# An attention layer of 4,096 queries: finishing work laid with the queries on the partitions, queries prepared two chunks ahead, and the last chunk's row sums on VectorE

**Trace summary.** The page is one execution under the profiler, slowest core; times in us unless marked ns, Lnnn a source line. Parts: engine busy times, 40 slices in busy tenths (PEclk is TensorE's granted clock), DMA queues, the critical chain, the costliest instruction groups (busy, mean ns, idle before and its releaser), DMA issues. The chain is left out here.

```text
span 3096.5 us, 40466 instructions
## 1 busy us (share of the span) xinstructions
PE 2851.9 (92%) x12588; PEld 1802.9 (58%) x12588; DVE 2460.0 (79%) x3676; ACT 1720.7 (56%) x1852; POOL 1671.7 (54%) x1046
## 2 busy tenths in 40 slices
PE   8999999999999998989998779898989999989885
PEld 6788777887787776768876444343434443434321
DVE  6888987888888978778887988697979797968631
ACT  5676666666665665657664024554454555445553
POOL 4445555654654443445543116666666666666775
PEclk9999999999999999999999779999999999999987
DMA  9999998999997876879996448788887878777774
GB/s 366 343 342 349 338 344 314 346 334 335 355 341 279 316 290 223 284 246 358 352 335 226 121 139 214 194 214 197 204 207 197 213 201 209 198 200 200 169 172 100
DMA packets 173399, 802.49 MB, mean 259 GB/s; under 512 B 18241, under 2 KB 23745, under 8 KB 107713
## 3 DMA queue, kind: packets, MB, share of 16 engines
q1 hardware_dynamic: 139296, 681.63, 61.6%
q0 software_dynamic: 32256, 117.45, 19.6%
q10 hardware_dynamic: 1696, 1.58, 0.2%
HBM read 674.77 MB, written 2.10 MB: 219 GB/s over the span
## 5 line engine op out<-in xcount | busy, mean ns | idle before, releaser
L550 DVE TENSOR_TENSOR adj_lo<-raw,adj_hi 128x2048 fp32r<-128x2048 f32 x512 | 1200.2, 2363 | 247.6 <-ACT adj_hi L370 240.9
L370 ACT ACTIVATE adj_hi<-raw 128x2048 fp32r<-128x2048 f32 x512 | 978.4, 1916 | 491.6 <-DMA raw<-adj_t_dram 338.1
L1008 ACT ACTIVATE E<-psum 128x512 f32<-128x512 f32 x1024 | 575.5, 595 | 579.9 <-PE psum L1117 433.0
L939 POOL TENSOR_TENSOR E_pair<-E 128x1024 f32<-128x1024 f32 x240 | 598.6, 2494 | 304.1 <-DMA E_sum<-E_pair 131.0
L1255 DVE CUSTOM_DVE_ANT_0 masked<-psum,mask_q 128x512 bf16<-128x512 f32 x896 | 570.7, 685 | 110.5 <-PE psum L1075 106.8
L450 PE MATMUL psum<-adj_hi,x_hi 128*128 128x512 f32 x2048 | 587.3, 409 | 37.9 <-POOL x_lo L333 18.5
L1117 PE MATMUL psum<-QB,K 98*128 98x512 f32 x1024 | 583.4, 604 | 0.0
L457 PE MATMUL psum<-adj_lo,x_hi 128*128 128x512 f32 x2048 | 556.5, 394 | 15.8 <-DVE adj_lo L550 15.6
L453 PE MATMUL psum<-adj_hi,x_lo 128*128 128x512 f32 x2048 | 557.7, 395 | 3.5 <-issue 3.5
L1115 PE MATMUL psum<-mask_t,ident_b 128*128 128x512 bf16 x1024 | 413.0, 403 | 68.7 <-ACT E L1008 68.2
L450 PEld LDWEIGHTS psum<-adj_hi,x_hi 128*128 128x128 f32 x2048 | 385.1, 191 | 150.3 <-issue 40.2
(11 more groups left out here) (149 smaller groups left out, 2044.3 us busy)
## 6 DMA issues: line engine op xcount, KB each, us to landing
raw<-adj_t_dram SPq DMA_DIRECT2D x448, 1024.0 KB, 7.1
E_sum<-E_pair POOLq DMA_DIRECT2D x224, 512.0 KB, 5.2
raw<-adj_dram SPq DMA_DIRECT2D x64, 1024.0 KB, 6.9
raw_q<-adj_dram SPq DMA_DIRECT2D x128, 512.0 KB, 5.0
raw_t<-adj_t_dram SPq DMA_DIRECT2D x128, 512.0 KB, 4.5
K<-E SPq DMA_DIRECT2D x96, 64.0 KB, 2.0
out_dram<-y SPq DMA_DIRECT2D x8, 256.0 KB, 2.5
w_sb<-weights_dram ACTq DMA_DIRECT2D x1, 960.0 KB, 8.5
```

What stands on the lines that cost most here:

```text
L370: act.activation(adj_hi[:, slot, :], raw[:, slot, :], ACT.Copy, **sums)\
L550: nc.vector.tensor_tensor(adj_lo[:, slot, :], raw[:, slot, :], adj_hi[:, slot, :].bitcast(F32), ALU.subtract)\
L939: pool.tensor_tensor((E_pair if q else E_sum)[:, part_], E[:, q % 2, part_], E[:, 2 + q % 2, part_], ALU.add).then_inc(pair_added, 1)
L1008: act.activation(E[:, exp_slot(t), h * CHUNK:(h + 1) * CHUNK], bank(h % 2), ACT.Exp)\
```

**Starting point.**

| | before |
|---|---|
| time, median of 3 runs | 3095.25 us (3093.72 to 3107.9) |
| profiled execution | 3098.43 us, span 3096.5 us |
| TensorE / VectorE busy share | 92% / 79% |
| ScalarE / GpSimd busy share | 56% / 54% |
| TensorE, VectorE busy in 2560 to 2720 us | 150.73, 130.56 of 160 us |
| GpSimd pair sum E_pair, 128x1024 | 240 times, 2494 ns |
| exp, 128x512 | 1024 times, 595 ns |
| ScalarE waited for E_pair, 2900 to 3096 us | 33.0 us |

**Computes.**

```python
q = (x @ Wq + bq).reshape(n, H, C)            # n 4096, H 4 heads, C 32
k = (x @ Wk + bk).reshape(n, H, C)
v = (x @ Wv + bv).reshape(n, H, C)
attn = jnp.einsum('nhc,mhc->hnm', q, k) / np.float32(np.sqrt(C))
mask = adj == 0.0
neg = jnp.where(mask[None], -jnp.inf, attn)
m = jnp.max(neg, axis=-1, keepdims=True)
e = jnp.where(mask[None], 0.0, jnp.exp(neg - jnp.where(all_inf, 0.0, m)))
denom = jnp.sum(e, axis=-1, keepdims=True)
alpha = e / jnp.where(denom == 0.0, 1.0, denom)
out = jnp.einsum('hnm,mhc->hnc', alpha, v)
out = jnp.transpose(out, (1, 2, 0)).reshape(n, C * H)
x_r = x @ Ws + bs
beta = jax.nn.sigmoid(jnp.concatenate([out, x_r, out - x_r], axis=-1) @ Wb)
return beta * x_r + (1.0 - beta) * out
```

**Modification.**

- x is turned once per chunk in the first phase and written back over V; xc, xt and their copies go. A "rest" step turns it back for the residual.
- Queries lie in three buffers of one tile Q and are made two chunks ahead, in steps 15 to 21; QA, QB and the copy between them go. The side scores start in step 0. Row maxima go through their own bank and are copied by ScalarE.
- Denominators, gate and mix have the queries on the partitions. The denominators come from 32 products with one column each (E as the stationary operand) where there were 8 of 512 columns; the gate from 8 products with 1 or 4 columns where there were two of 512. The reciprocal is of 128x16 elements.
- In the last chunk VectorE adds each tile of exponentials into E_sum (two additions of 128x1024 a tile); GpSimd and the adding DMAs have no part in it.
- The chunk loop is unrolled on all engines; the 15 constants are loaded one a tile.

```diff
-        QA = sb("QA", [P, HEADS, CHUNK], F32R)
-        QB = sb("QB", [P, HEADS, CHUNK], F32R)
+        Q = sb("Q", [P, 3, HEADS, CHUNK], F32R)
...
+        XR_AT, GATE_AT, TURN_AT, REST_AT, NORM_AT, STORE_AT = 6, 7, 8, 10, 14, 18
+        QUERY_AT = (15, 17, 19, 21)
...
+            room = [4 if t % 2 == 0 else 5 for t in range(NT)]
...
-                for c in range(NC):
+                for c in range(NC - 1):
                     for q in range(PAIRS):
...
                 def count(c, part):
...
-                    for h in range(HEADS):
-                        src = (E_sum, E_pair)[part][:, h * CHUNK:(h + 1) * CHUNK]
-                        mm = nc.tensor.matmul(bank(DEN_BANK)[h * C:(h + 1) * C, :], ones[:, :], src,
-                                              start=(part == 0), stop=(part == 1))
+                    for t in range(QT):
+                        for h in range(HEADS):
+                            at = den_cols[part].start + HEADS * t + h
+                            src = (E_sum, E_pair)[part][:, h * CHUNK + t * P:h * CHUNK + (t + 1) * P]
+                            mm = nc.tensor.matmul(bank(ROW_BANK)[:, at:at + 1], src, ones[:, 0:1],
+                                                  start=True, stop=True)
...
+                def gate_parts(c):
+
+                    pe.wait_ge(sums_read, c + 1)
+                    for t in range(QT):
+                        at = part_cols.start + HEADS * t
+                        nc.tensor.matmul(bank(ROW_BANK)[:, at:at + HEADS], att_sums[:, t * P:(t + 1) * P],
+                                         gate_att[:, :], start=True, stop=True)
+                    for t in range(QT):
+                        at = gate_x_cols.start + t
+                        mm = nc.tensor.matmul(bank(ROW_BANK)[:, at:at + 1], XT(c)[:, t * P:(t + 1) * P],
+                                              gate_x[:, 0:1], start=True, stop=True)
+                    mm.then_inc(gate_parts_done, 1)
...
-                    chain.link(nc.vector.tensor_scalar(spread[:, :, 96].bitcast(F32R), row_max[:, :], -1.0, None,
-                                                       ALU.mult))
+
+                    at_least(dve, max_done, QT * c + t)
+                    chain.link(nc.vector.scalar_tensor_tensor(spread[:, :, 96].bitcast(F32R), row_max[:, :], -2.0,
+                                                              row_max[:, :], op0=ALU.mult, op1=ALU.add))
...
-                    chain.link(nc.vector.reciprocal(beta[:, part_], beta[:, part_]))
...
+                    chain.link(nc.vector.reciprocal(inverse[:, :], denoms[:, :]))
...
+                def add_last(t):
+
+
+                    for hp in range(2):
+                        part_ = slice(2 * hp * CHUNK, 2 * (hp + 1) * CHUNK)
+                        dve.wait_ge(exp_done, HEADS * (NT * (NC - 1) + t) + 2 * hp + 2)
+                        if t == 1:
+                            dve.wait_ge(counted, 2 * (NC - 2) + 1)
+                        else:
+                            dve.wait_ge(last_added, 2 * (t - 2) + hp + 1)
+                        before = E[:, exp_slot(0), part_] if t == 1 else E_sum[:, part_]
+                        nc.vector.tensor_tensor(E_sum[:, part_], before, E[:, exp_slot(t), part_], ALU.add)\
+                            .then_inc(last_added, 1)
```

More of the change, by code:

```diff
@@ L94, in graph_kernel @@
         minus_half = sb("minus_half", [P, PT])
-        rows = sb("rows", [P, 3, D])
+        rows = sb("rows", [P, 6, D])
         wq_sb = sb("wq_sb", [P, HEADS, 3 * C])
@@ L347, in _, with load_constant @@
                 def _(act):
[L348 to L356, removed]
+                    def load_constant(i):
+                        dst, src = ((w_sb[:, :, :], weights), (cols[:, :], bias_cols),
+                                    *((rows[:, r, :], bias_rows[r].partition_broadcast(P)) for r in range(6)),
+                                    (wq_sb[:, :, :], wq_rep), (wk_sb[:, :], wk), (bq_sb[:, :], bq_rep),
+                                    (bk_sb[:, :], bk_col), (wv_sb[:, :], wv), (ws_sb[:, :], ws_perm),
+                                    (wb_sb[:, :], wb_cols))[i]
+                        act.dma_start(dst, src).then_inc(consts_in, 16)
                     def half_body(h, hs):
@@ L544, in constants @@
                                                     ALU.mult).then_inc(setup_dve, 1)
+                        scale = float(C) ** -0.5
+                        nc.vector.tensor_scalar(wq_sb[:, :, :], wq_sb[:, :, :], scale, None, ALU.mult)\
+                            .then_inc(head_setup, 1)
+                        nc.vector.tensor_scalar(bq_sb[:, :], bq_sb[:, :], scale, None, ALU.mult)\
+                            .then_inc(head_setup, 1)
+                        chain.link(nc.vector.memset(gate_att[:, :], 0.0))
+                        for g in range(HEADS):
+                            own = slice(g * C, (g + 1) * C)
+                            nc.vector.tensor_tensor(gate_att[own, g:g + 1], wb_sb[own, 0:1], wb_sb[own, 2:3], ALU.add)\
+                                .then_inc(head_setup, 1)
+                        chain.link(nc.vector.tensor_tensor(rows[:, RWX, :], rows[:, RWX, :], rows[:, RWD, :],
+                                                           ALU.subtract))
+                        for g, of in enumerate((ws_sb[:, :], rows[:, RBS, :])):
+                            chain.link(nc.vector.tensor_tensor(rows[:, RWD, :], of, rows[:, RWX, :], ALU.mult))
+                            chain.link(nc.vector.tensor_reduce(gate_x[:, g:g + 1], rows[:, RWD, :], AX.X, ALU.add))
+                        nc.vector.tensor_scalar(gate_x[:, 1:2], gate_x[:, 1:2], 0.5, None, ALU.mult)\
+                            .then_inc(head_setup, 1)
                     def half_body(h, hs):
@@ L753, in side_order, with side_bank @@
[L753 to L778, removed]
+        def side_bank(number):
+            return bank(SIDE_BANKS + number % SIDES)
@@ new lines, in XT, with side_order, put @@
+        def XT(c):
+            return V[:, QT * c:QT * (c + 1), :].rearrange("p t d -> p (t d)")
+        den_cols = (slice(0, 16), slice(16, 32))
+        part_cols = slice(32, 48)
+        gate_x_cols = slice(48, 52)
+        def side_order(c):
+            order = [[] for _ in range(NT + 1)]
+            room = [4 if t % 2 == 0 else 5 for t in range(NT)]
+            def put(t, item):
+                order[t].append(item)
+                room[t] = room[t] - 1
+            if c > 0:
+                for t, kind in ((XR_AT, "xr"), (TURN_AT, "turn"), (REST_AT, "rest")):
+                    put(t, (kind, c - 1))
+            if c + 2 < NC:
+                for h in range(HEADS):
+                    put(QUERY_AT[h], ("query", c + 2, h))
+            if c + 1 < NC:
+                t = 0
+                for tile in range(QT):
+                    for u in range(HEADS * KC):
+                        while room[t] == 0:
+                            t = t + 1
+                        quarter, within = u // 8, u % 8
+                        put(t, ("score", c + 1, tile, within // 2, 2 * quarter + within % 2))
+                    order[t + 2].insert(0, ("maximum", c + 1, tile))
+                assert t + 2 == NT - 1
@@ L779, in side_order @@
             return order
         def first_order():
-            steps = [("x",), ("key", 0)] + [("query", h) for h in range(HEADS)] + [("xr",), ("value", 0)]
+            steps = [("turned", 0), ("key", 0)] + [("query", 0, h) for h in range(HEADS)] + [("value", 0)]
             for kc in range(KC):
@@ L789, in first_order @@
                         steps.append((("turned", "key", "value")[TURN_KEY_VALUE.index(u)], kc + 1))
+                    if kc == 1 and u in SECOND_QUERIES:
+                        steps.append(("query", 1, SECOND_QUERIES.index(u)))
                     steps.append(("first", t, h, kc))
                     if kc == KC - 1 and t > 0 and h == 1:
-                        steps.append(("maximum", t - 1))
-            return steps + [("maximum", QT - 1)]
+                        steps.append(("maximum", 0, t - 1))
+            return steps + [("maximum", 0, QT - 1)]
+        ON_SIDES = ("query", "first", "score", "xr", "turn", "rest")
+        sequence = [item for item in first_order() if item[0] in ON_SIDES]
+        for c in range(NC):
+            sequence += [item for items in side_order(c) for item in items if item[0] in ON_SIDES]
+        sequence += [(kind, NC - 1) for kind in ("xr", "turn", "rest")]
+        number_of = {item: number for number, item in enumerate(sequence)}
         def key_parts(kc):
             return E[:, 2 + kc % 2, 0:CHUNK], E[:, 2 + kc % 2, CHUNK:2 * CHUNK]
[L799 to L803, removed]
         def exp_slot(t):
@@ L809, in quarter_of @@
         def quarter_of(c, i):
[L811 to L816, removed]
+            quarter = QUARTERS * (c + 1) + i + 2
+            return quarter if quarter < QUARTERS * NC else None
```

(157 more changed lines are left out.)

444 lines of the change are left out of this document (184 added, 260 removed).

**Predicted.** No single engine was taken to bound the chunks. 3095 - 42 (seven chunks) - 25 (last chunk) - 12 (tail) gave 3016 us, likeliest put at 3022 since the pair-sum chain remains in seven chunks; range 2980 to 3065 us.

**Effect.** Run time went up by 1.5%.

The changed kernel takes 3143.81 us (median, 3136.17 to 3150.53) against 3095.44 us before: 1.0147 times as long, 95% interval 1.0112 to 1.0182. It is slower by 1.5%, and the interval lies well clear of 1.

The account below looks back on a forecast made before the run.

Parts of the forecast that it names:

- The price of the small products: TensorE in each chunk: 80 small product instructions estimated at 13 us, where 20 wide ones took about 3.9 us.
- I take 150 us a chunk: Seven chunks: each falls from 156.1 to 150 us, counted as 7 times 6, 42 us saved.
- 9.5 us of new TensorE work: TensorE in each chunk: extra time of the small products over the wide ones, 9.5 us more a chunk.
- the gain of an even schedule: Chunk start: side scores from step 0 even out VectorE's load, busy 1.91 of 10 us there and nearly full later.
- TensorE's real work is 130 of 156 us: Middle chunks: TensorE really works some 130 of the 156 us, given as reason for taking 150 us a chunk.
- the adding DMA of 8.08 us "at the boundary": Chunk boundary: pair sum (2.49 us) and adding DMA (8.08 us) release a pair every 10.6 us, against 9.8 allowed.
- VectorE was hardly relieved: VectorE in the chunks: it was to lose the reciprocal (3.91 us), some copies and a slow write.
- The last chunk: Last chunk, 131 us held by pair sums and DMAs: 3.3 us a tile makes 106 us, 25 saved.
- The tail: From 3059 us to the end, 37.5 us: loses DMA-bound sums, reciprocals, wide gate products; 25 us, 12 saved.
- everything before the first exp: Constants, setup and first phase together: a change of 0 to -3 us.
- The other side: Slower kernel: small products cost 0.24 us an instruction, evening out wins nothing, seven chunks grow 15 us each; about 3163 us.
- the 4 in 100 that "slower" got: Whole kernel: chance 0.04 of slower, against 0.91 for faster by over 0.5% and 0.05 for within 0.5%.

**Why the prediction was wrong.**

**The main cause.** The kernel became 48 us slower because the softmax denominators are made by 32 products of one column a chunk, each loading a 128x128 fp32 block of exponentials as weights, in place of 8 products of 512 columns. With the wide products put back in the changed kernel it took 3069.65 us instead of 3143.81; the kernel before, with its denominators alone made by small products, took 3188.29 us instead of 3095. One removed, one added: the same part decides both. (The kernel with the wide products put back does not bring its sums into the new layout, so 3069.65 us is not yet the time of a usable kernel.)

**The price of the small products.** The prediction put 80 small instructions at 13 us a chunk. Measured, they took 5.0, 3.5 and 2.9 us in one chunk, 11.4 in all, so their own time was about right, though partly by luck: at full clock 32 of them take 3.47 us, 0.11 us each and less than the 0.17 us estimated, but part of them ran at half clock, where 32 take 6.96 us. By "TensorE: Matmul & The Clock Gate" of the Trainium skill, section "LDWEIGHTS (loading the stationary operand)", the time of a weight load goes by its columns and not by its rows; an estimate from its formula for 128 columns is 107 ns. The 0.11 us an instruction at full clock agrees.

**The step that failed** is "I take 150 us a chunk", where 9.5 us of new TensorE work were set against the gain of an even schedule and only the products' own time was charged. A middle chunk took 168.6 us. Put alone into the kernel before, the small denominator products lengthen one by 13.3 us (155.7 to 169.0) where their own time explains 4.9. TensorE's granted clock fell from 0.97 to 0.94 in that run, worth some 5.4 us by an estimate from those two figures. And the other engines wait for the burst. Around the two bursts shown ScalarE stands idle for 8.96 and 8.12 us before the next scores reach it. In one whole chunk of the changed kernel (2835 to 2999 us) it waited 76.5 us for scores against 57.1 before (2775 to 2926 us), VectorE 31.5 us for side products against 11.8, and GpSimd 8.6 and 1.5 us for the small products to have read its sums, a wait that the kernel before does not have there. These waits overlap, so they don't add up to the loss.

The prediction's reason for charging so little was that TensorE's real work is 130 of 156 us; no row shows that figure or that the other 26 us could take in extra products. Its other row for the step, the adding DMA of 8.08 us "at the boundary", stands at 2734.83 us, 38 us before the boundary at 2772.89.

**VectorE was hardly relieved.** The prediction took away the reciprocals (3.9 us), some copies and a slow write, and did not ask what the remaining finishing steps would cost where they now stand. The four reciprocals of a chunk did shrink to one of 0.25 us, and the write from 0.90 to 0.20 us on average in chunks 1 to 6. But VectorE's busy time fell by 2 us a chunk only (763.98 to 751.77 us in six). Three steps, a guard against zero, a subtraction and four multiply-adds, took 2.3, 2.5 and 3.9 us beside GpSimd's sums, against 0.17, 0.69 and 1.14 us in the tail, where GpSimd is idle. This is not new work: the kernel before has a guard, a subtraction, a multiplication and an addition of 128x512 in each middle chunk, and there none of them met a pair sum, so they took 0.69 us each. With these steps left out the changed kernel took 3103.3 us, 40 us less; a middle chunk was 4.8 us shorter. The Trainium skill's page "SBUF — State Buffer", section "Who interferes with whom", says that a VectorE instruction with two inputs in SBUF contends with a GpSimd instruction that reads SBUF. The same page of the Trainium skill, section "Summary: rules for kernel authors", has the one that issues second wait until the first has finished. The trace agrees: the subtraction was started 0.45 us into a pair sum of 2.37 us and ended 0.55 us behind it, 2.47 us in all, and took 0.69 us without one.

**The last chunk** was forecast to save 25 us and saved 11.2. Its steady pace was right (3.35 us a tile, forecast 3.3), but it also finishes the chunk before, with the same bursts: with wide denominator products it took 112 us instead of 124, so 12 of the 14 missing us are the same cause.

**The tail** saved 15.6 us where 12 were forecast, and everything before the first exp 9.4 where up to 3 were. With wide denominator products the tail took 15.3 us, 4 less still.

**The other side.** The prediction's way to a slower kernel was that the small products cost 0.24 us an instruction and nothing is won by evening out, so that chunks grow by 15 us. The chunks grew by 12.9, for the reason named, but not by that price: 0.11 us at full clock, and the rest in the clock and in what waits. That 12.9 lies near 15 is luck. It deserved far more than the 4 in 100 that "slower" got, since the prediction itself had TensorE as the engine that pays.

**What stays open.** How much of the loss is the clock and how much the burst's hold on the other engines was not isolated: spreading the same products over more score products left both the clock (0.93) and the chunk (168.3 us) where they were. Nor do the small products account for all of the clock: with wide denominator products in the changed kernel it was 0.95 over the middle chunks, against 0.97 before, and stood at 0.50 for 5 us behind a wait of TensorE at a chunk's start. Whether starting the side scores in step 0 gains anything by itself is open too. No run undid the schedule alone, and chunk 0, which finishes no other chunk, can't tell: it took 159.0 us against 154.5, but the same chunk 0 ranged from 152.4 to 159.5 us over the changed kernel and its variants. With wide products and without the guard, the subtraction and the multiply-adds a chunk took 150.9 us, close to the 150 that were forecast, but that holds less work than the kernel needs.

**What to carry to other kernels.**

Putting the long axis on the partitions makes the elementwise work tiny, but the reduction that feeds it may turn from few wide products into many with a weight load each; count those at the engine's load rate (0.11 us an instruction here), then expect more on top from the lower clock and from the engines that get nothing meanwhile: here 4.9 us of products made a chunk 13.3 us longer. A part of a change that adds work to an engine on the path is worth a separate run before the rest: here the rest, with the sums still in the wrong layout, ran 26 to 38 us under the kernel before, and this part hid it. Price a VectorE operation with two inputs in SBUF from rows in which GpSimd is at work beside it, if that is where it will stand; a step that cost 0.69 us in its old place can cost 2.5 us in its new one.

**What the runs showed of the hardware.**

- TensorE's granted clock fell although the engine was busy without a gap: from 0.99 to 0.50 (2.4 to 1.2 GHz) from one stretch of 5 us to the next, while a burst of 32 instructions with one moving column and 16 with one or four ran. With such products strewn between score products it went from 1.00 to 0.63 and 0.69, again with TensorE busy all the time.
- The clock stood at half behind a wait too, with wide denominator products: 0.50, after a stretch in which TensorE was busy 2.10 of 5 us.
- A one-column fp32 product of the program is two instructions, of 0.11 us each at 2.4 GHz and 0.22 us at 1.2 GHz (32 in 3.47 and in 6.96 us).
- A VectorE operation of 128x16 elements took 2.26 us while GpSimd added 128x1024 blocks, and 0.17 us without: the wait for GpSimd's instruction doesn't shrink with the operand (128x512 elements took 2.47 and 0.69 us).
